# Seven half-block products a quad in place of eight for the last five blocks of w1 and w3, with all of w2 kept in DRAM

**Profiler page.** One profiled execution on the slowest core, in us unless ns is written; L12 is line 12 of the kernel. 1 busy time (PEld: TensorE's weight loads), 2 busy tenths in 40 slices (PEclk: granted clock), 3 DMA queues, 4 the chain that ended last, 5 costly groups with the idle time before them and its releaser, 6 DMA issues.

```text
span 2120.4 us, 27720 instructions; the slowest of 8 cores (2092.1 to 2120.4 us)
## 1 busy us (share of the span) xinstructions
PE 2000.7 (94%) x9478; PEld 963.3 (45%) x9478; DVE 1135.8 (54%) x1466; ACT 892.0 (42%) x885; POOL 368.5 (17%) x383
## 2 busy tenths in 40 slices
PE   3777999999999999999999999997899999999996
PEld 3766344444444444444444444443344444444443
DVE  6997202004778775555644544487344435566655
ACT  3886666564222226666654644422121212222210
POOL 0000001000333342232310000254111111111111
PEclk8887789999999999999999999999999999999998
DMA  9998979996899979999896977847986869887762
GB/s 294 319 336 266 296 261 309 322 317 226 261 303 295 303 249 285 315 291 316 283 311 200 317 255 259 294 161 190 214 208 183 212 177 278 237 247 225 228 198 89
DMA packets 220183, 547.69 MB, mean 258 GB/s; under 512 B 114220, under 2 KB 114220, under 8 KB 180780
## 3 DMA queue, kind: packets, MB, share of 16 engines
q1 hardware_dynamic: 140476, 345.05, 54.3%
q0 software_dynamic: 33488, 116.96, 17.9%
q10 hardware_dynamic: 46080, 83.91, 11.1%
HBM read 416.33 MB, written 106.43 MB: 247 GB/s over the span
## 4 chain that ended last, share of the span: by engine, by line
PE 78%; DVE 7%; DMA 7%; DVEq 3%; issue 2%; ACT 2%; SPq 1%; ACTq 0%; POOLq 0%
PE ps L828 48%; PE ps L904 13%; PE ps L853 11%; PE ps L884 2%; DMA stg<-w2T 2%; DVEq L1125 1%; PE ps L815 1%; DMA w2q_scr<-stg 1%; DMA stg<-h_scr 1%; DVE i L939 1%; PE ps L742 1%; DMA stg<-w1B 1%; DVE i L924 1%; DVE sh L947 1%; SPq L574 1%
## 5 line engine op out<-in xcount | busy, mean ns | idle before, releaser
L828 PE MATMUL ps<-wq,qx 128*128 128x512 fp8e4 x5536 | 1204.6, 381 | 2.2 <-DVE sh L1124 1.4
L828 PEld LDWEIGHTS ps<-wq,qx 128*128 128x128 bf16 x5536 | 543.6, 98 | 662.5 <-issue 33.6
L1282 ACT ACTIVATE i<-stg,th 128x2048 int16<-128x2048 f32 x132 | 262.3, 1998 | 251.6 <-DVE wq L1014 86.3
L1275 ACT ACTIVATE stg<-stg 128x2048 f32<-128x2048 f32 x120 | 228.9, 1912 | 61.0 <-DMA stg<-w2T 20.8
L1124 DVE TENSOR_TENSOR sh<-ps,sh 128x512 f32<-128x512 f32 x154 | 105.9, 688 | 261.2 <-PE ps L828 173.9
L1014 DVE TENSOR_SCALAR wq<-i 128x2048 fp8e4<-128x2048 int16 x88 | 122.5, 1393 | 210.4 <-ACT i L1282 198.6
L1371 ACT ACTIVATE sh<-ps,sx 128x512 f32<-128x512 f32 x154 | 104.4, 678 | 165.2 <-PE ps L828 116.1
L853 PE MATMUL ps<-at,qx 128*128 128x512 fp8e4 x704 | 161.4, 382 | 11.8 <-ACT at L1371 9.0
L1294 ACT ACTIVATE i<-stg,hsq 128x1408 int16<-128x1408 f32 x64 | 93.6, 1463 | 170.8 <-DMA stg<-h_scr 162.2
L1432 ACT ACTIVATE sh<-at,hsd 128x512 f32<-128x512 f32 x64 | 46.1, 720 | 258.4 <-DVE at L1235 258.4
L904 PE MATMUL ps<-wq,qx 128*128 128x512 fp8e4 x640 | 148.6, 379 | 0.0
(11 more groups left out here) (137 smaller groups left out, 1699.7 us busy)
## 6 DMA issues: line engine op xcount, KB each, us to landing
stg<-w2T SPq DMA_DIRECT2D x88, 1024.0 KB, 9.2
stg<-w1B SPq DMA_DIRECT2D x84, 1024.0 KB, 11.4
stg<-w3B SPq DMA_DIRECT2D x84, 1024.0 KB, 11.6
stg<-h_scr SPq DMA_DIRECT2D x64, 704.0 KB, 6.3
h_scr<-sh ACTq DMA_DIRECT2D x154, 256.0 KB, 8.3
at<-x POOLq DMA_DIRECT2D x27, 1024.0 KB, 9.9
at<-bc_scr POOLq DMA_DIRECT2D x64, 384.0 KB, 13.3
at<-part_scr POOLq DMA_DIRECT2D x16, 1024.0 KB, 7.0
```

What stands on the lines that cost most here:

```text
L828: ins = pe.matmul(bank(u)[:], qx[:, t * C + c * 128:t * C + (c + 1) * 128], wq_s((m, hb))[:, c * HB:(c + 1) * HB], start=(c == 0), stop=(c ...
L1275: sc.activation(stg_s(p), stg_s(p), AF.Abs, accum_out=mcol(p)).then_inc(s_pc, 1)
L1282: sc.activation(i16_s(n), stg_s(p), AF.Copy, scale=wscale(PIECES[p][1])).then_inc(s_pc, 1)
```

**Starting point.**

| what | busy us, share | note |
|---|---|---|
| TensorE matmul | 2000.7, 94% | granted clock 0.966 of full speed on this core |
| TensorE weight load | 963.3, 45% | runs beside the matmuls |
| VectorE | 1135.8, 54% | the clip to fp8 takes 1218 to 1250 ns between 910 and 1560 us |
| ScalarE | 892.0, 42% | silu of a 128x512 bank takes 673 ns between 910 and 1560 us |
| GpSimd | 368.5, 17% | |
| chain that ended last | PE 78%, DVE 7%, DMA 7% | 48% of the span is the matmul of `units` (L828) |

**Task.**

```python
def act_quant(x):                      # one scale a token
    scale = 127.0 / jnp.clip(jnp.max(jnp.abs(x), axis=-1, keepdims=True), EPS)
    return jnp.clip(jnp.round(x * scale), -128.0, 127.0) / scale

def weight_quant(w):                   # one scale a matrix, values -1, 0, 1
    scale = 1.0 / jnp.clip(jnp.mean(jnp.abs(w)), EPS)
    return jnp.clip(jnp.round(w * scale), -1.0, 1.0) / scale

def bitlinear(x, w):
    return jnp.einsum('bsd,hd->bsh', act_quant(x), weight_quant(w))

def ffn(x, w1, w2, w3):                # x (2048, 2048); w1, w3 (5632, 2048); w2 (2048, 5632)
    h = jax.nn.silu(bitlinear(x, w1)) * bitlinear(x, w3)
    return bitlinear(h, w2)

xn = layernorm(x)
s = recurrent(xn)                      # 96 channels, 16 states: conv, selective scan, out_proj
out = x + s * silu(ffn(xn, w1, w2, w3))
```

**Modification.** Blocks 6 to 10 of w1 and w3 leave the plain loop. Their work is cut into 40 steps (`DQS`), each of four token tiles of one block of one matrix, that is two quads of two tiles. In a quad the two tiles, the two halves of the 16 channel chunks and the two halves of 256 columns form a 2x2 by 2x2 product, done by seven products of eight 128x256 matmuls each in place of eight. The sums of token halves (`XS`, VectorE) are made once; `qx` becomes f16. The sums of weight halves (GpSimd, `t_sum`) are made for each block. Partial results are copied out by ScalarE and added by VectorE. All 44 rounded chunks of w2 go to DRAM and come back; the int16 of a piece is written into its own slot of `stg`, so a slot is free again behind the clip (for w2, behind the store). Up to three pieces stand behind each step. The scans start at unit 56 with 4 units between, where it was 84 with 5; the result of the scans waits in DRAM. The sums of w2 halves and the turning of h move to the last steps and behind them.

```diff
+for _hb in range(HS, NHB):          # HS = 6
+    _ord = "a0 a1 b0 b1 a2 b2 a3 b3" if _hb == NHB - 1 else "a0 a1 b0 b1 a2 a3 b2 b3"
+    for _s in _ord.split():
+        DQS.append((_s[0], _hb, int(_s[1])))
+for _d, (_k, _hb, _j) in enumerate(DQS):
+    _w = AFTER[U_S + 4 * _d]
+    _i = _d % 8
+    _n = 0
+    if _hb + 1 < NHB:
+        if _i < 4:
+            _put(_w, ("q", "1", _hb + 1, _i))
+            _n = 1
+        elif _i in (5, 6):
+            for _q in range(2):
+                _put(_w, ("q", "3", _hb + 1, 2 * (_i - 5) + _q))
+            _n = 2
+    while _m2 and _n < 3:
+        _put(_w, _m2.pop(0))
+        _n += 1
...
+        while _q2 and _n < 3:
+            _put(_w, _q2.pop(0))
+            _n += 1
-SPILL_P = {QPIECE[("2", k, 0)]: k for k in range(KH, NK2)}
+SPILL_P = {QPIECE[("2", k, 0)]: k for k in range(NK2)}
+WORD = [(0, P1), (1, P1), (0, P5), (1, P5), (0, P6), (1, P6), (0, P2), (1, P2),
+        (0, P7), (1, P7), (0, P3), (1, P3), (0, P4), (1, P4)]
-U_SC0, SCD = 84, 5
+U_SC0, SCD = 56, 4
+    stgi = lambda p: stg_s(p)[:, 0:1024].bitcast(I16)
             elif o in SPILL_P:
                 sy.wait_ge(s_w2s[o % NSTG], 16 * (SPILL_SLOT[o % NSTG].index(o) + 1))
-            elif o < NP:
+            elif o in QORD:
+                sy.wait_ge(s_q2, QORD[o] + 1)
+            else:
                 sy.wait_ge(s_pc, PASS_DONE[o])
...
+        def group(out, lhs, rhs, first):
+            for c in range(8):
+                ins = pe.matmul(out, lhs[:, c * 128:(c + 1) * 128], rhs(c),
+                                start=(first and c == 0), stop=(c == 7),
+                                skip_group_check=not first)
+            ins.then_inc(s_wp, 1)
...
+                if i == P1:
...
+                    group(Y[:, 0:256], XA(t0, 0), lambda c: raw[:, c, 0:256], True)
+                elif i == P5:
...
+                    group(E[:, 0:256], XS(p, 0), lambda c: T[0][:, c, :], True)
+                elif i == P6:
...
+                    pe.wait_ge(s_ec, ec(d, "e1", e))
+                    group(Y[:, 0:256], XS(p, 1), lambda c: T[1][:, c, :], False)
...
+                    pe.wait_ge(s_vc, vc(d, "c22", e))
+                    group(Y[:, 0:256], XA(t0 + 1, 1), lambda c: T[2][:, c, :], False)
...
         def scale_piece(p):
-            n = QORD[p]
             sc.wait_ge(s_stg[p % NSTG], 16 * (p // NSTG + 1))
-            if n >= 2:
-                sc.wait_ge(s_q2, n - 1)
-            sc.activation(i16_s(n), stg_s(p), AF.Copy, scale=wscale(PIECES[p][1])
+            sc.activation(stgi(p), stg_s(p), AF.Copy, scale=wscale(PIECES[p][1])
                           ).then_inc(s_pc, 1)
...
+        for d in range(ND + 1):       # ScalarE
...
+                    copy_out(d, "e1", e, P1, evp(e)[:, 0:256])
...
+                    copy_out(d, "p5", e, P5, p5p(e))
+            if d:
+                if DQS[d - 1][0] == "a":
+                    final_a(d - 1, 1)
...
+            if d < ND:
+                for e in range(2):
+                    copy_out(d, "u2", e, P6, evp(e)[:, 256:512])
+                for p in AFTER[U_S + 4 * d]:
+                    pass_piece(p)
...
+            if d < ND and DQS[d][0] == "a":
+                final_a(d, 0)
```

More of the change, by code:

```diff
@@ L139 @@
 _q2 = [("q", "2", k, 0) for k in range(NK2)]
-for _hb in range(EARLY, NHB):
-    _q = [("q", m, _hb + 1, q) for m in "13" for q in range(4)] if _hb + 1 < NHB else []
+for _hb in range(EARLY, HS):
+    _q = [("q", m, _hb + 1, q) for m in "13" for q in range(4)]
     for _t in range(NT):
@@ L145 @@
             _put(_w, _q.pop(0))
[L146 to L157, removed]
-    assert not _q
+        if _m2 and _t < 15:
+            _put(_w, _m2.pop(0))
+    assert not _q
+D_SUM2 = None
+for _d, (_k, _hb, _j) in enumerate(DQS):
[11 more added lines that the diff above has]
+    while _m2 and _n < 3:
+        _put(_w, _m2.pop(0))
+        _n += 1
+        if not _m2:
+            D_SUM2 = _d + 1
+            _n = 3
+    if D_SUM2 is not None and _d >= D_SUM2 + 1:
+        while _q2 and _n < 3:
+            _put(_w, _q2.pop(0))
+            _n += 1
 assert not _m2 and not _q2
-U_SUM2 = UI[("b", EARLY + 2, NT - 1)]
-U_TOT2 = U_SUM2 + 2
+D_TOT2 = D_SUM2 + 1
+D_Q2 = max(d for d in range(ND) if any(PIECES[p][:2] == ("q", "2") for p in AFTER[U_S + 4 * d]))
+assert D_Q2 <= D_L + 3
 NP = len(PIECES)
@@ L218, with wp, ec, vc @@
 NPS = 8
+WORD = [(0, P1), (1, P1), (0, P5), (1, P5), (0, P6), (1, P6), (0, P2), (1, P2),
+        (0, P7), (1, P7), (0, P3), (1, P3), (0, P4), (1, P4)]
+WPOS = {x: i + 1 for i, x in enumerate(WORD)}
+EPOS = {(n, e): 2 * i + e + 1 for i, n in enumerate(("e1", "p5", "u2")) for e in range(2)}
+VPOS = {(n, e): 2 * i + e + 1 for i, n in enumerate(("c11", "c22", "c12")) for e in range(2)}
+def wp(d, e, i):
+    return 14 * d + WPOS[(e, i)]
+def ec(d, n, e):
+    return 6 * d + EPOS[(n, e)]
+def vc(d, n, e):
+    return 6 * d + VPOS[(n, e)]
 def m_read(m):
@@ L454, in build_core_program @@
     s_mm = SEM("s_mm")
+    s_wp = SEM("s_wp")
+    s_ec = SEM("s_ec")
+    s_vc = SEM("s_vc")
+    s_ss = SEM("s_ss")
+    s_ts = SEM("s_ts")
+    s_yo = SEM("s_yo")
+    s_yl = SEM("s_yl")
+    s_w1l = [SEM(f"s_w1l{i}") for i in range(2)]
     s_ea = SEM("s_ea")
@@ L540, in load_h @@
             if n < 2:
-                slot_wait(max(p for p in range(NP) if p % NSTG == n))
+                for i in range(2):
+                    slot_wait(max(p for p in range(NP) if p % NSTG == i))
             else:
@@ L579, in _ @@
                 load_piece(p)
[L580 to L588, removed]
+        load_h(0)
+        load_h(1)
+        for n in range(NHP):
             if n == 4 * (NP2 + 1):
                 sy.wait_ge(s_mf, NM1)
-                for i in range(KH - N_RB):
-                    sy.dma_start(out=w2c(KH + N_RB + i), in_=dr["w2q_scr"][KH + N_RB + i]
-                                 ).then_inc(s_w2x, 16)
                 sy.dma_start(out=outproj_sb, in_=dr["outprojT"][:]).then_inc(s_op, 16)
@@ L639, in add_y @@
                             ).then_inc(s_ya, 1)
-        for u in range(NU):
+        for u in range(U_S):
             kind, hb, t = UNITS[u]
@@ L659, in _ @@
                     load_bc(s + 1)
-            if u == U_SC0 + SCD * 2 * NST:
+            if u == U_YA:
                 add_y(2 * NST - 1)
[L662 to L681, removed]
@@ new lines, in _ @@
+        for i in range(4):
+            t_sum(("1", HS), i)
+        for d in range(ND):
+            kind, hb, j = DQS[d]
+            for p in AFTER[U_S + 4 * (d - 1)] if d else []:
+                if p in SPILL_P:
+                    g.wait_ge(s_q2, QORD[p] + 1)
+                    g.dma_start(out=dr["w2q_scr"][SPILL_P[p]], in_=stg8(p)
+                                ).then_inc(s_w2s[p % NSTG], 16)
+            if d % 8 < 2:
+                for i in range(2):
+                    t_sum(("3", hb), 2 * (d % 8) + i)
+            if d % 8 >= 6 and hb + 1 < NHB:
+                for i in range(2):
+                    t_sum(("1", hb + 1), 2 * (d % 8 - 6) + i)
+            if d in (D_L + 3, D_L + 4):
+                g.wait_ge(s_wp, 14 * d)
+                for i in range(NSTG):
+                    g.wait_ge(s_w2s[i], 16 * len([p for p in SPILL_SLOT[i]
+                                                  if d > D_L + 3 or SPILL_P[p] < KH]))
+                for k in (GA, GB)[d - D_L - 3]:
+                    g.dma_start(out=w2c(k), in_=dr["w2q_scr"][k]
+                                ).then_inc(s_w1l[d - D_L - 3], 16)
@@ new lines, in _ @@
+        g.wait_ge(s_w1l[0], 16 * len(GA))
+        for i in range(QH):
+            if i == 7:
+                g.wait_ge(s_w1l[1], 16 * len(GB))
+            g.tensor_tensor(T1(i), B12(i), B11(i), ALU.subtract, saturate=False
+                            ).then_inc(s_t1, 1)
+        g.drain()
+        for i in range(QH):
+            g.tensor_tensor(T3(i), B22(i), B12(i), ALU.subtract, saturate=False
+                            ).then_inc(s_t3, 1)
+        g.wait_ge(s_wp, 14 * ND)
+        g.wait_ge(s_vc, 6 * ND)
@@ L692, in store_part @@
+        g.wait_ge(s_hm, NT * NHB)
+        g.dma_start(out=yb[:], in_=dr["y_scr"][:]).then_inc(s_yl, 16)
+        for i in range(8):
+            g.dma_start(out=w2c(KH + i), in_=dr["w2q_scr"][KH + i]).then_inc(s_w2l, 16)
         def store_part(q, e, i, h):
@@ L698, in _ @@
             if 1 <= q <= 4:
-                for i in range(8 + 3 * (q - 1), 8 + 3 * q):
+                for i in range(8 + 14 * (q - 1) // 4, 8 + 14 * q // 4):
                     g.dma_start(out=w2c(KH + i), in_=dr["w2q_scr"][KH + i]
@@ L819, in _ @@
                     ins.then_inc(s_mm, 1)
-        for u in range(NB, NU):
+        for u in range(NB, U_S):
             kind, hb, t = UNITS[u]
@@ L858, in _ @@
         pe.wait_ge(s_q2, NQ)
-        pe.wait_ge(s_tf, 2 * QH)
-        pe.wait_ge(s_t3, QH)
+        for i in range(2):
+            pe.wait_ge(s_w1l[i], 16 * len((GA, GB)[i]))
         for q in range(NQD):
```

(139 more changed lines are left out.)

354 lines of the change are left out of this document (241 added, 113 removed).

**Estimate beforehand.** The prediction took TensorE to bound the changed blocks: 2115.6 us before, less 69 for cheaper products, plus 26 for the slot loop and 12 for the passage to w2, gives 2085 us, likeliest range 2050 to 2130 us.

**After the run.** Change in run time: +6.7%.

The changed kernel is slower: 2270.73 us (median of 10 runs, 2238.36 to 2422.06) against 2117.54 us before in the same comparison, a ratio of 1.0665 (95% interval 1.0603 to 1.0726). The profiled execution took 2238.36 us, 116.4 us more than that of before. It is the fastest of the ten: the ratio stands for some 141 us, and what the other runs lost beyond these 116 us was not profiled.

A forecast was written before the change was run, and what follows sets the result against it.

The forecast's parts named there:

- TensorE gains 69 us: In the five changed blocks, 4480 matmuls of 256 columns at 109 ns take 488 us in place of about 557 us.
- The 77 ns of a transpose: 128-column transposes, each with its own load, ran at 77 ns a pair, so the weight load was taken as hidden.
- The slot loop: In steps with w2 rounding, slots free late delay TensorE 0 to 2.5 us a step, 1.3 on average: 26 us.
- the load's term: In the loop of two w2 pieces in a row of steps, the load into a slot takes 7.9 us.
- The way named for the other side: Slot loop binds in all 36 steps with pieces, 90 us, giving 2149 us; slower by over 2% had chance 0.13.
- The passage to w2: Between the last step and the w2 stage, turning h and most w2 sums add 12 us to 11.6 us of idle.
- Sums of weight halves on GpSimd: In the steps of the quads, these sums take about 4 us each on GpSimd and fit in their steps.

**Why the prediction was wrong.**

The forecast was 2085 us, faster by 1.4%; the kernel became slower by 6.65%, outside the range of 2050 to 2130 us.

**The main cause.** The pieces of weights that stream in beside the quads hold up TensorE. With loads, rounding, clips and stores of these pieces cut to 64 of 2048 columns, the stage of the quads, from the first 256-column matmul to the first matmul of w2, fell from 661.1 to 565.9 us (median of cores). In its middle, without the first 60 and the last 77 us, the loss against unhindered matmuls went from 90 us to nothing. On the slowest core of the changed kernel this middle, 960 to 1500 us, lost 103 us. There are four slots; three pieces stand in a bunch in ScalarE's order, ahead of the copies that TensorE's next products wait for; and since int16 is now written into the slot itself, a slot stays taken until VectorE's clip in the next step, for w2 until the store has landed. In the changed kernel TensorE waited 75.1 us for these copies between 960 and 1500 us, while the DMA engines were busy for 0.71 to 0.76 of the time and stood nearly still between bunches of loads: it is the time around the loop and not the mean bandwidth that binds. With only the loads cut the stage was 58 us shorter, with only the stores of w2 cut 16 us. That the slot is held longer than before, and that the pieces stand in a bunch, was read from the waits and the chain; no run gave the pieces more slots or spread them out, so the shares of the two stay open.

**The second cause.** The sums at the two ends of the stage. With token sums, the first block's weight sums and the w2 sums cut small and the pieces left whole, the stage fell to 600.2 us and the ratio from 1.0665 to 1.0329; 48 of these 61 us came from the two ends, the rest from the middle, for a reason that is open. They stand in VectorE's fixed order ahead of what TensorE needs, and GpSimd makes the other half of them.

The slowest core adds up so: 66 us gained by the form, 103 lost in the middle, 40 at the entry, and 40 at the exit where the passage of before took 9; together 108 us of the 116 by which the profiled execution is longer.

Step by step:

- *TensorE gains 69 us, since a 256-column matmul costs half of 217.6 ns with its weight load hidden.* Right. With the pieces cut small, 3828 matmuls took 420 us, 109.7 ns each at a clock of 1.00; the whole would take 491 us where the plain form took 557, a gain of 66 us. The 77 ns of a transpose with its own load in the trace of before was a good bound.
- *The slot loop (a slot is taken for clip, store and the next load) gives back 26 us, 1.3 us a step over the 20 steps that round w2.* This step failed, by its size; the mechanism was the one measured. The middle lost 103 us. In the steps ahead of the rounding of w2, priced at nothing, 14.4 steps took 208 us where 12.3 each make 177: 2.1 us a step. In those with it, 21.1 steps took 332 us and not 260: 3.4 us a step, more than the upper end of the 0 to 2.5 us that the prediction averaged to 1.3. A late piece holds back the silus and the copies behind it in ScalarE's order: in one turn of the loop, from a clip at 1241.8 us through a store and a load, TensorE went on 21.3 us later, with a step at 12.3 us. The store was taken at 3.9 us and took 5.4. The load was taken at 7.9 us, and 7.5 was the median in the steps that round w2, so the load's term was right there; in that turn it took 10.15 us, and 8.8 to 11.2 us (medians) in the steps ahead of them, which had no term. The way named for the other side, the loop binding in every step at 2.5 us each, 90 us and 2149 us, was near the truth for this part, and had deserved a higher chance than 0.13.
- *The clock had no term.* 79 of the 103 us are idle time; the other 24 are matmuls at a lower granted clock (461.0 us busy for 3979 matmuls, 115.9 ns each), which was 0.97 from 960 to 1168 us, 0.92 from there to 1500 us, and 0.65 at the entry. The fall came behind gaps: after a stop of 21.2 us at the exit, 32 matmuls took 6.42 us, 201 ns each, at a granted clock of 0.56 of full speed, that is nearly all at the lower level, 1.2 GHz. With pieces and sums both cut, and without gaps, the clock was 1.00 over 440 us.
- *The passage to w2 costs 12 us more, on 11.6 us of idle before.* It was sized too low, and the other end of the stage was forgotten. (Of the 11.6 us, which are all of TensorE's idle from 1310 to 1470 us, the wait at the passage itself is 9.0.) The exit took 77 us for 334 matmuls, a loss of 40 us; the entry 59.3 us for 174, also 40 us. At the entry the token sums need the scans' result stored first, and VectorE made those of the first four pairs from 899 to about 940 us while TensorE stood for 32 us.
- *Sums of weight halves on GpSimd fit in their steps.* In the middle, yes: with the pieces cut, its 4 us operations stood beside a TensorE without gaps. At the two ends, no.

**A theory that fell.** VectorE and GpSimd shut each other out at both ends. The timeline of the changed kernel around the exit:

```profile
1505.33 15.72 POOL L839 TENSOR_TENSOR wq<-qx 128x1024 fp8e4<-128x1024 fp8e4 x8
...
1507.45 20.56 DVE L1289 TENSOR_TENSOR wq<-qx,wq 128x1024 fp8e4<-128x1024 fp8e4 x1 [8.85 <-POOL wq L839]
...
1521.02 5.91 POOL L839 TENSOR_TENSOR at<-qx 128x1024 fp8e4<-128x1024 fp8e4 x3
...
1531.41 6.17 PEld L998 LDWEIGHTS ps<-wq,qx 128*128 128x128 f16 x32 [21.47 <-issue]
1531.44 6.42 PE L998 MATMUL ps<-wq,qx 128*128 128x256 fp8e4 x32 [21.21 <-DVE ps L1484]
```

A VectorE sum that otherwise takes 1.21 us took 20.56 us and ended about a microsecond behind the last of GpSimd's eleven. The Trainium skill, "SBUF — State Buffer", section "Who interferes with whom", says that a VectorE operation with two SBUF inputs contends with a GpSimd operation that reads SBUF; the trace agrees. I took that for the cause of the losses at the ends. But with GpSimd's four first sums held back and a drain behind each w2 sum, the token sums of the third and fourth tile pair took 0.69 us and the long w2 sum 1.23 us, and the stage stayed at 658.7 us, against 661.1 on the same four cores; the two ends lost 7 us less of their 80. At the entry TensorE then stood 12.2 and 7.3 us, on one core, for GpSimd's sums, made behind VectorE's. So it made little difference whether the two engines shut each other out or took turns: either way their sums come one after the other ahead of TensorE's work, and with less of them the ends lost 31 us and not 80 (medians of cores). What the ends would take if both engines could work side by side no run shows.

**What to carry to other kernels.**

A product form that saves TensorE work pays only if what streams in beside it keeps its slack: before taking it, go once around the loop of each staging slot (load, first engine, second engine, store) and compare it with slots times step, and with where the piece stands in the first engine's order. A bunch of pieces ahead of a copy that TensorE waits for turns each late load into a TensorE stop; count such a delay whole and not as an average. And price the one-off sums at both ends of a new stage: 48 us here, most of the 66 us that the form gains.

**What the runs showed of the hardware.**

- A 128x256 fp8 matmul with a fresh 128x128 f16 weight load each time ran at 109.7 ns over 420 us, with a load of 98 ns beside each: the load stayed hidden at half the columns.
- VectorE's element-wise sum of two SBUF operands (128x1024 f16) took 0.69 us alone and 4.15 us beside GpSimd's sums of 128x2048 fp8, that is, as long as one of GpSimd's operations beside it (3.9 to 4.1 us). A sum of 128x1024 fp8 that takes 1.21 us alone, started in a run of eleven GpSimd operations without a drain, took 20.56 us and ended about 1 us behind the whole run; with a drain behind each of GpSimd's, it took 1.23 us and later ones 3.0 us, in turns with GpSimd.
- A store of 8 KB from GpSimd's queue landed after 4.6 us in the middle of the stage while full loads ran, and after 1.7 us when the loads were small too; a store of 256 KB took 5.4 us and, beside small loads, 2.5 us. In these runs the latency of a store hung more on the loads in flight (2.9 us) than on its size (0.8 us).
